# Grouping the attention products of two key blocks, and moving ScalarE's exponentials ahead of its copy

### What does this kernel compute?

```python
h = jnp.maximum(_layernorm(x), 0.0)
x = x + _L0_gnn_ref(h, adj, ...)          # graph attention, 12 heads, elu, gate
h = jnp.maximum(_layernorm(x), 0.0)
q, k, v = _heads(h @ Wq + bq), _heads(h @ Wk + bk), _heads(h @ Wv + bv)
scores = jnp.einsum('bhqd,bhkd->bhqk', q, k) / np.sqrt(64)
probs = jax.nn.softmax(scores + jnp.where(adj, 0.0, -9e15)[:, None], axis=-1)
ctx = jnp.einsum('bhqk,bhkd->bhqd', probs, v)     # heads joined to 384 columns
x = x + ctx @ Wf + bf
```

### What was edited?

On TensorE, `attend` runs only in even entries, there for the two key blocks `e - 6` and `e - 5` one after the other, between the scores and the transposes; odd entries have scores, transposes and projections. On ScalarE, the exponentials of an entry stand ahead of the copy of the transposed bank and of `context_hi`. The number of operations is the same.

```diff
 # ScalarE
             def slot(att, f, tail, pre):
                 for e in range(E):
+                    if att is not None:
+                        exponentials(att, e, 0)
+                        exponentials(att, e, 1)
                     turned = entry_at(att, tail, e, NT)
                     if turned is not None:
                         evacuate(*turned)
                     pair = pair_at(att, tail, e, 5)
                     if pair is not None:
                         context_hi(*pair)
-                    if att is not None:
-                        exponentials(att, e, 0)
-                        exponentials(att, e, 1)
...
 # TensorE
                 for e in range(E):
                     if att is not None:
                         scores(att, e)
-                    for step, lag in ((turn_prob, NT), (attend, NT + 1)):
-                        entry = entry_at(att, tail, e, lag)
-                        if entry is not None:
-                            step(*entry)
+                    if e % 2 == 0:
+                        for lag in (NT + 2, NT + 1):
+                            entry = entry_at(att, tail, e, lag)
+                            if entry is not None:
+                                attend(*entry)
+                    entry = entry_at(att, tail, e, NT)
+                    if entry is not None:
+                        turn_prob(*entry)
```

### What does the profiler show before the change?

The page is one execution under the profiler, slowest core; times in us unless marked ns, Lnnn a source line. Parts: engine busy times, 40 slices in busy tenths (PEclk is TensorE's granted clock), DMA queues, the critical chain, the costliest instruction groups (busy, mean ns, idle before and its releaser), DMA issues.

```text
span 1939.5 us, 30372 instructions
## 1 busy us (share of the span) xinstructions
PE 1805.1 (93%) x9744; PEld 1122.9 (58%) x9744; DVE 1440.1 (74%) x2877; ACT 1040.4 (54%) x2392; POOL 539.8 (28%) x474
## 2 busy tenths in 40 slices
PE   4999999999999999778999999999999999999996
PEld 3555555555555555435666666666666666666664
DVE  2888899998999999755767766676667666767652
ACT  4455555554455555326665666566656655665551
POOL 0000111111111011015543654365346534653000
PEclk9999999999999999998999999999999999999997
DMA  3433533334454343413133134323422331332011
GB/s 91 141 131 131 188 132 135 137 137 153 137 207 137 137 153 116 153 58 120 55 130 130 50 106 138 104 76 103 141 81 83 119 139 65 102 119 82 24 38 60
DMA packets 103152, 220.23 MB, mean 114 GB/s; under 512 B 10114, under 2 KB 72084, under 8 KB 102996
## 3 DMA queue, kind: packets, MB, share of 16 engines
q1 hardware_dynamic: 93396, 205.31, 30.8%
q10 hardware_dynamic: 9600, 12.99, 1.9%
HBM read 154.32 MB, written 63.95 MB: 113 GB/s over the span
## 4 chain that ended last, share of the span: by engine, by line
PE 35%; issue 7%; ACT 6%; DVE 5%; DMA 2%; ACTq 1%; DVEq 0%; POOL 0%; SPq 0%
PE a_ps_f L1540 12%; PE a_ps_p L1593 7%; PE a_ps_o L1606 6%; PE a_ps_s L1582 6%; PE a_ps_m L1540 3%; ACT a_prob L1486 2%; DVE a_raw L325 2%; ACT a_h L307 2%; DMA a_rdn_all<-rdn_rows_scratch 1%; DVE a_prob L1672 1%; DMA rdn_rows_scratch<-a_rdnT 1%; ACTq L1462 1%; ACT a_guest L294 1%; ACT a_s_hi L1450 1%; DVE a_res L1710 0%
## 5 line engine op out<-in xcount | busy, mean ns | idle before, releaser
L1174 DVE SCALAR_TENSOR_TENSOR g_prob<-g_g_all,g_qb,g_adjT 128x512 f32<-128x512 f32 x768 | 546.1, 781 | 74.8 <-PE g_ps_o L1042 74.5
L1042 PE MATMUL g_ps_o<-g_prob,g_h 128*33 128x512 f32 x1536 | 356.5, 600 | 9.2 <-DVE g_prob L1174 9.2
L1486 ACT ACTIVATE a_prob<-a_prob,a_neg_max 128x512 f32<-128x512 f32 x384 | 273.5, 714 | 126.7 <-DVE a_neg_max L1672 126.7
L1672 DVE CUSTOM_DVE_ANT_0 a_prob<-a_ps_s,a_mask 128x512 f32<-128x512 f32 x384 | 249.1, 686 | 80.1 <-PE a_ps_s L1582 79.3
L1593 PE MATMUL a_ps_p<-a_ident,a_prob 128*128 128x128 f32 x1536 | 211.4, 281 | 16.8 <-ACT a_prob L1486 16.8
L1593 PEld LDWEIGHTS a_ps_p<-a_ident,a_prob 128*128 128x128 f32 x1536 | 165.8, 142 | 90.6 <-issue 60.5
L1659 DVE SCALAR_TENSOR_TENSOR a_s_lo<-a_ps_f,a_b_cols,a_s_hi 128x512 fp32r<-128x512 f32 x92 | 69.1, 751 | 193.2 <-ACT a_s_hi L1450 157.8
L1606 PE MATMUL a_ps_o<-a_probT,a_v 128*64 128x512 f32 x768 | 208.8, 622 | 2.4 <-DVE a_context L1697 2.4
L1042 PEld LDWEIGHTS g_ps_o<-g_prob,g_h 128*33 128x33 f32 x1536 | 84.0, 111 | 213.2 <-issue 175.4
L725 POOL TENSOR_TENSOR g_rstd<-g_mv,a_minus_half 128x4 f32<-128x4 f32 x16 | 23.4, 1464 | 638.6 <-DVE g_mv L1094 623.8
L1492 ACT ACTIVATE a_probT<-a_ps_p 128x512 f32<-128x512 f32 x192 | 114.1, 594 | 140.4 <-PE a_ps_p L1593 140.1
(11 more groups left out here) (156 smaller groups left out, 3744.9 us busy)
## 6 DMA issues: line engine op xcount, KB each, us to landing
g_g_all<-g_rows_scratch SPq DMA_DIRECT2D x96, 512.0 KB, 5.7
raw_scratch<-g_raw SPq DMA_DIRECT2D x16, 794.0 KB, 4.9
a_raw<-raw_scratch SPq DMA_DIRECT2D x16, 794.0 KB, 7.2
g_xin<-x SPq DMA_DIRECT2D x16, 768.0 KB, 7.2
h_scratch<-g_h SPq DMA_DIRECT2D x16, 768.0 KB, 3.3
gate_scratch<-g_gate SPq DMA_DIRECT2D x16, 768.0 KB, 7.4
a_gate<-gate_scratch SPq DMA_DIRECT2D x16, 768.0 KB, 8.9
a_h<-h_scratch SPq DMA_DIRECT2D x16, 768.0 KB, 9.5
```

The source lines that it names most:

```text
L1042: pe.matmul(ps_o[pr % 2][64 * a:64 * a + GE + 1, :], h2[att.parity][:, m, h], prob[:, n % 8], start=m == 0, stop=m == NT - 1).then_inc(pro ...
L1174: dve.scalar_tensor_tensor(out=prob[:, n % 8], in0=g_all[:, g_slot(b, pr) + a], scalar=qb[p][:, m, h:h + 1], in1=adjT[p][:, m], op0=ALU.ma ...
L1486: act.activation(tile, tile, ACT.Exp, bias=neg_max[:, h, t:t + 1], scale=-1.0, accum_out=den[:, h, t:t + 1]).then_inc(exp_done.sem, 1)
L1672: dve.tensor_tensor_reduce(out=prob[:, prob_slot(b, g, t, a)], in0=ps_s[a][:, :], in1=mask[b.parity][:, t], scale=-1.0 / AE ** 0.5, scalar ...
```

### How long did it take before?

| | before |
|---|---|
| time, median of 3 runs | 1937.37 us (1935.91 to 1942.39) |
| time of the profiled execution | 1941.65 us |
| its span in the profile | 1939.5 us |
| TensorE (PE) busy | 1805.1 us, 93% |
| VectorE (DVE) busy | 1440.1 us, 74% |
| ScalarE (ACT) busy | 1040.4 us, 54% |
| GpSimd (POOL) busy | 539.8 us, 28% |
| granted TensorE clock, mean | 0.987 |

### Faster or slower?

Run time stayed within half a per cent, up by 0.5%.

The changed kernel takes 1947.29 us (median of 5 runs, 1943.87 to 1949.83) where the kernel before takes 1936.57 us on the same chip: a ratio of 1.005 with a 95% interval of [1.0033, 1.0066]. It is slower by about 10 us. Operations and instructions are the same in number (30372).

The account below looks back on a forecast made before the run. The prediction took TensorE to set the time in the dense stage. It counted 16 us saved on seams less 6 us given back for later copies, 10 us faster: 1927 us, range 1915 to 1942 us.

Parts of the forecast that it names:

- So I count nothing for the reordering.: ScalarE's order: the transposes' 9.8 us wait for exponentials becomes the second product's wait for ScalarE's copy; counted as nothing.
- One seam between transposes and products fewer: TensorE, dense stage: one seam of 0.166 us removed in each of 96 entry pairs, saving 16 us.
- 6 us back: Even entries: transposes about 1.0 us later delay VectorE's copy and all behind it; 6 us of the saving lost.
- The strongest way to the other side: Scores wait for VectorE's maxima in two even entries per batch: 32 us against 16 saved, 1953 us; slower had chance 0.14.

Follow-up runs that it names:

- the grouping alone: Changed kernel with ScalarE's program put back as before, TensorE's products still grouped in even entries: 1931.86 us, ratio 0.9973 to the kernel before.

### Why was the prediction wrong?

The prediction was 1927 us, 10 us faster; the kernel became 10 us slower, 1947.29 us. The main cause is ScalarE's new order. It puts ScalarE's part of the context (`context_hi`, which writes the rounded value `a_c_hi`) and its copy of the transposed bank behind the exponentials, and the exponentials wait for VectorE's maxima. In entries 4 to 7 of a slot, where VectorE has most to do (17.2 us of work, against 14.8 and 14.0 us in the other two groups of four), VectorE then waits for ScalarE in turn. With ScalarE's order put back, and nothing else, the kernel took 1931.86 us instead of 1947.29 us; with `context_hi` alone put back, 1933.91 us; with the new order alone and TensorE's program as before, it took 1965.03 us.

- *"So I count nothing for the reordering."* This is the step that failed. It looked only at TensorE: the transposes' wait for the exponentials (9.8 us) was to become a wait of the products for ScalarE's copy. That wait came (11.3 us), but not in exchange: with the grouping alone the 9.8 us were down to 0.3 us and the products waited 1.4 us, so the 11.3 us are a cost of the new order. And the step did not ask what else stood behind the exponentials in ScalarE's program. VectorE's `a_c_lo`, the remainder that rounding the context leaves, needs `a_c_hi`, and its wait grew from nothing listed to 64.6 us, 1.47 us at a time; the wait of `a_hT_lo` for `a_hT_hi` (the same split of the transposed input), which the copy now delays, went from 26.8 to 39.7 us. On the path the new order costs 1.26 us a slot: entries 4 to 7 took 25.09 us after the change and 23.83 us with the grouping alone. That is 20 us in 16 slots by the traces, and 15 us by the medians. The executions with the grouping alone had a lower mean granted clock (median 0.979; the changed kernel 0.984), for a reason that no run shows; at nearly the same clock, 0.986 and 0.985, the two took 1947.29 and 1926.95 us, 20 us apart. Of this `context_hi` is 13 us by the medians, and the copy probably the rest.

- *One seam between transposes and products fewer, 0.166 us for each pair of entries, 16 us in all.* The direction was right and the size too small. A pair of entries on TensorE became 0.53 us shorter. The term counted the idle time of the products' weight loads, and that rose from 28.8 to 61.9 us while the entries got shorter, so this idle time doesn't measure a seam; the distance between starts does. It shows that both seams from transposes to products went in a pair of entries, not one, and that two blocks of products in a row have one seam behind them instead of two, where the prediction had kept both: transposes and projections both use the whole 128x128 array, and between them there is no gap. Scores (64x128), transposes and projections (128x128) and products (128x64) change the shape 8 times in two entries before and 5 times after; 0.53 us over 3 changes is some 0.18 us for each. The Trainium skill, "TensorEngine Tiling (Array Packing)", section Tiling Modes, says that a change of the tiling mode drains the engine. The trace agrees: the load behind eight transposes starts 1.02 us after their start where it is a product's, and 0.83 us after it where it is a projection's.

- The saving arrives only where TensorE sets the pace. Entries 0 to 3 and 8 to 11, in which TensorE had been busy without a break, became 1.58 us a slot shorter, 25 us in 16 slots; entries 4 to 7 gave back more.

- *6 us back, since the transposes of an even entry come about 1.0 us later and VectorE's copies with them.* The mechanism was right, the size too small. Two key blocks' products now stand ahead of the transposes, not one: they start 2.77 us behind the scores instead of 0.89 us, so 1.9 us later. The grouping by itself costs 0.89 us a slot in entries 4 to 7 (23.83 us instead of 22.94 us), 14 us in 16 slots, while VectorE's copy waits 65.2 us for the transposes instead of 4.4 us. This share was read from the traces; no run held the transposes back alone, so that the copy is its whole cause isn't shown.

- *The strongest way to the other side: the later transposes make the scores wait 32 us more for VectorE's maxima, and the time is 1953 us.* This wait did come with the grouping alone: 41.1 us instead of 10.9 us, 30 us more. But the seams saved more than the 16 us set against it (25 us in entries 0 to 3 and 8 to 11 alone), and that kernel was faster than the one before (ratio 0.9973). That the changed kernel, at 1947.29 us, came out near this is luck: the new order made it slow, and in it the scores waited less, 33.5 us.

The sum, for 16 slots like the twelve measured in the traces: -25 us outside entries 4 to 7, +14 us for the grouping and +20 us for the order inside them, +9 us in all; the medians differ by +10.7 us, but the two whole traces, from the first scores to the last, by only 5.3 us.

Both costs come from engines that work through their programs in order. The Trainium skill, "Perfetto Trace Analysis", section Per-engine timelines, calls ScalarE and VectorE strict FIFO. The trace agrees: before the change ScalarE made `a_c_hi` ahead of the exponentials, before VectorE had the maxima, and after it `a_c_hi` waited behind them, although its operand was ready.

### What carries over to other kernels?

When an operation is moved ahead in an engine's program, look at everything it now stands in front of: ready work that used to fill the wait for another engine will share that wait, and if the other engine needs the result, the two wait for each other in turn. Read what a seam costs from the distance between starts, not from the idle time of the weight loads. Take a change in stages by the stage: here TensorE was 93% busy over the whole span, yet in 4 of 12 entries it already stood waiting for other engines (1.7 of 22.9 us), and all of the saving was lost there. And compare the granted clocks before the medians: with the grouping alone the executions ranged from 1924.44 us at a mean clock of 0.988 to 1938.05 us at 0.974, and its median shows 6 us of the 11 to 16 us that it gained at the clock of 0.988.

### What did the hardware show?

Eight 128x128 transposes and the projection after them ran without a seam (0.83 us for eight loads, then the next load at once), although the operands change from float32 to float32r, the type that the kernel declares for `a_hT_hi`. Where a 128x64 product came next, in the kernel before, the load behind the same eight started only 1.02 us after them.
